# Middle pass of a four-layer convolution chain: convolution half a slot later, masks turned in its place, over-threshold rows first in the queue

**Profile.** How to read it: one execution, slowest core, us unless ns; L and a number is a source line. 1 busy time by engine, 2 the same in 40 slices (tenths; PEclk the granted TensorE clock), 3 DMA queues, 4 the chain that set the end, 5 groups by cost and what they waited for, 6 DMA issues and landing times. The chain is left out here.

```text
span 6744.5 us, 81301 instructions
## 1 busy us (share of the span) xinstructions
PE 5751.1 (85%) x26280; PEld 2916.3 (43%) x26280; DVE 3540.2 (52%) x6477; ACT 2787.6 (41%) x4163; POOL 2046.2 (30%) x2127
## 2 busy tenths in 40 slices
PE   7999999999999999999488898888988889886000
PEld 4544545444454544545244444444444444443000
DVE  5333333333333333333377777777777777775332
ACT  3111111111111111111266666666666666663677
POOL 2334333343333434333132223223332232321000
PEclk9999999999999999999799999999999999998555
DMA  1443434434344443434344445544455444543899
GB/s 53 114 107 99 121 95 115 105 100 120 95 116 104 104 117 97 119 99 107 107 119 126 130 124 138 138 125 129 124 138 138 125 130 124 138 119 95 369 425 400
DMA packets 1063852, 918.23 MB, mean 136 GB/s; under 512 B 976904, under 2 KB 981256, under 8 KB 981512
## 3 DMA queue, kind: packets, MB, share of 16 engines
q1 hardware_dynamic: 1063568, 914.48, 47.5%
HBM read 340.74 MB, written 338.69 MB: 101 GB/s over the span
## 5 line engine op out<-in xcount | busy, mean ns | idle before, releaser
L566 PE MATMUL p_tt<-tt_hi,p_xT_hi 128*128 128x512 f16 x4096 | 1553.7, 379 | 24.6 <-DMA p_xT_lo<-p_x_lo 19.3
L566 PE MATMUL p_tt<-tt_lo,p_xT_hi 128*128 128x512 f16 x4096 | 1553.5, 379 | 0.0
L566 PE MATMUL p_tt<-tt_hi,p_xT_lo 128*128 128x512 f16 x4096 | 1553.4, 379 | 0.0
L911 PE MATMUL p_f<-p_mask,p_blur 128*128 128x512 f32 x2048 | 972.9, 597 | 31.2 <-issue 26.0
L655 DVE SCALAR_TENSOR_TENSOR p_x<-p_tt,p_x 128x512 f32<-128x512 f32 x256 | 177.1, 692 | 1522.6 <-PE p_tt L566 1522.6
L917 PE MATMUL p_q<-p_sq,p_blur 128*128 128x512 f32 x2048 | 967.8, 595 | 1.7 <-ACT p_sq L999 1.4
L599 ACT ACTIVATE p_x_hi<-p_hat 128x512 f16<-128x512 f32 x256 | 161.1, 629 | 1939.4 <-DVE p_hat L673 1928.6
L873 POOL TENSOR_TENSOR p_mask<-p_mask,p_step 128x512 f32<-128x512 f32 x256 | 344.1, 1344 | 1579.8 <-DVE p_step L1124 1578.0
L566 PEld LDWEIGHTS p_tt<-tt_hi,p_xT_hi 128*128 128x128 f16 x4096 | 401.0, 98 | 507.2 <-DMA p_xT_lo<-p_x_lo 19.6
L1124 DVE SCALAR_TENSOR_TENSOR p_step<-p_var,p_step 128x512 f32<-128x512 f32 x512 | 340.1, 685 | 528.5 <-ACT p_var L990 528.3
L566 PEld LDWEIGHTS p_tt<-tt_hi,p_xT_lo 128*128 128x128 f16 x4096 | 401.0, 98 | 484.1 <-issue 1.4
(11 more groups left out here) (111 smaller groups left out, 9109.0 us busy)
## 6 DMA issues: line engine op xcount, KB each, us to landing
x_rows<-p_x SPq DMA_DIRECT2D x128, 1024.0 KB, 6.3
y_rows<-p_y SPq DMA_DIRECT2D x128, 1024.0 KB, 4.7
p_y<-y_rows SPq DMA_DIRECT2D x128, 1024.0 KB, 7.5
p_x<-x_rows SPq DMA_DIRECT2D x128, 1024.0 KB, 7.2
p_x<-in_x_dram SPq DMA_DIRECT2D x64, 1024.0 KB, 8.7
out_dram<-p_relu SPq DMA_DIRECT2D x64, 1024.0 KB, 9.2
p_xT_hi<-p_x_hi SPq DMA_TRANSPOSE x256, 2.4
p_xT_lo<-p_x_lo SPq DMA_TRANSPOSE x256, 2.5
```

The source lines that it names most:

```text
L566: last = nc.tensor.matmul(tt_ps[n % 2][:], a[:, k, :], group(b[:, k, :], n), start=(k == 0 and i == 0), stop=(k == BLOCKS - 1 and i == 2))
L911: last = nc.tensor.matmul(f_ps[o][:], blur[:, h, P * o:P * o + P], flat(part(mask, t.place(2), cg, h)), start=(h == 0), stop=(h == 1))
```

**Old kernel.**

| what | value |
|---|---|
| time, median of 3 | 6743.56 us |
| profiled execution: its time / its span | 6746.28 us / 6744.5 us |
| mean granted TensorE clock, whole span | 0.921 |
| middle pass, stretch from 4000 to 4960 us: slots | 22 |
| busy there: PE / DVE / ACT / POOL | 857.75 / 719.03 / 652.59 / 279.79 us |
| granted TensorE clock there | 0.93 |

**Reference program.**

```python
x = x + tt_matvec(gn(x))                 # layer 0: a tensor-train matrix over all 2048 features, + bias
x = x + relu(batchnorm(conv3x3(gn(x))))  # layer 1
m = clip(gn(x), 0, 1)                    # layer 2, per channel, 7x7 Gaussian blur
for _ in range(2):
    f = blur(m)
    w = exp(-10 * max(blur(m * m) - f * f, 0))
    m = w * f + (1 - w) * m
x = x + (m > 0.5)
x = x + relu(batchnorm(conv3x3(gn(x))))  # layer 3
```

**Change tried.** On TensorE, the first half of the convolution (two of four banks) moves behind the second channel half of iteration 1, and the transposes of the next mask take its place. ScalarE normalises one tile further ahead (t+2), late in the slot, and its relus are spread over the first half; it squares the second mask half and takes the first blur square of iteration 2 before it normalises x3. VectorE takes the statistics of the convolution a slot later (t-3), early in it, then clips the next mask, and only then makes the x3 sum; the low half of x3 comes before the last two units. SyncE turns the over-threshold mask first and stores y3 and its statistics a slot later. GpSimd's list stays as it was. The last slot is one further.

```diff
--- before.py
+++ after.py
@@ -813,9 +813,6 @@
             def slot(t):
                 f = t + 3
                 g = t + 4
-                if exists(g, tiles):
-                    need(sp, relu_done, t.times(1, 3))
-                    sp.dma_start(ys[:, g.place(2)].rearrange("p w k -> p (w k)"), y1_d[g.times(1)]).then_inc(y_in[g.place(2)], 16)
                 if exists(t - 1, tiles):
                     sp.wait_ge(over_done, t.times(2))
                     sp.sem_inc(turn_clear, 1)
@@ -823,6 +820,16 @@
                     sp.sem_inc(turn_clear, 1)
                     for o in range(2):
                         sp.dma_start_transpose(out=over_rows[:, :, o, :], in_=flat(over[:, o])).then_inc(over_in, 16)
+                if exists(t - 3, tiles):
+                    sp.wait_ge(y3_done, t.times(4, -8))
+                    sp.dma_start(y3_d[t.times(1, -3)], y3[:].rearrange("p w k -> p (w k)")).then_inc(y3_stored, 16)
+                if exists(g, tiles):
+                    need(sp, relu_done, t.times(1, 3))
+                    sp.dma_start(ys[:, g.place(2)].rearrange("p w k -> p (w k)"), y1_d[g.times(1)]).then_inc(y_in[g.place(2)], 16)
+                if exists(t - 3, tiles):
+                    sp.wait_ge(y3_stats, t.times(1, -2))
+                    sp.dma_start(stats_d[t.times(1, -3)], y_st[:].rearrange("p c s -> p (c s)")).then_inc(st_stored, 16)
+                if exists(t - 1, tiles):
                     sp.wait_ge(x3_done, t.times(2))
                 if exists(f, tiles):
                     sp.dma_start(xs[:, f.place(4)], x1_d[f.times(1)]).then_inc(x_in[f.place(4)], 16)
@@ -834,13 +841,8 @@
                     sp.sem_inc(turn_clear, 1)
                     for out, rows in ((x3T_hi, x3_hi), (x3T_lo, x3_lo)):
                         sp.dma_start_transpose(out=out[:], in_=rows[:].rearrange("p w k -> p (w k)")).then_inc(x3T_in, 16)
-                if exists(t - 2, tiles):
-                    sp.wait_ge(y3_done, t.times(4, -4))
-                    sp.dma_start(y3_d[t.times(1, -2)], y3[:].rearrange("p w k -> p (w k)")).then_inc(y3_stored, 16)
-                    sp.wait_ge(y3_stats, t.times(1, -1))
-                    sp.dma_start(stats_d[t.times(1, -2)], y_st[:].rearrange("p c s -> p (c s)")).then_inc(st_stored, 16)
-
-            slots(sp, slot, -3, 3, tiles - 5, tiles + 1)
+
+            slots(sp, slot, -3, 3, tiles - 5, tiles + 2)
             sp.wait_ge(x3_stored, 16 * tiles)
             sp.wait_ge(y3_stored, 16 * tiles)
             sp.wait_ge(st_stored, 16 * tiles)
@@ -920,10 +922,8 @@
 
             def conv(t, n):
 
-                if n >= 2 and exists(t + 3, tiles):
+                if exists(t + 3, tiles):
                     pe.wait_ge(mask_in, t.times(4, n + 13))
-                elif n < 2 and exists(t + 2, tiles):
-                    pe.wait_ge(mask_in, t.times(4, n + 9))
                 elif exists(t - 1, tiles):
                     pe.wait_ge(y3_done, t.times(4, n - 3))
                 if n == 0:
@@ -942,27 +942,23 @@
                 if cur:
                     unit(t, 0, 0, 0)
                     unit(t, 0, 0, 1)
+                if nxt:
+                    pe.wait_ge(xhat_done, t.times(1, 2))
+                    for j in range(4):
+                        if exists(t - 3, tiles):
+                            pe.wait_ge(y3_done, t.times(4, j - 11))
+                        else:
+                            need(pe, mask_in, t.times(4, j + 1))
+                        for k in range(CG):
+                            c = CG * (j // 2) + k
+                            last = nc.tensor.transpose(ps[j][:, P * k:P * k + P], xhat[:, HW * c + P * (j % 2):HW * c + P * (j % 2) + P], ident)
+                        last.then_inc(tr_mask, 1)
+                if cur:
+                    unit(t, 0, 1, 0)
+                    unit(t, 0, 1, 1)
                 if old:
                     conv(t - 2, 0)
                     conv(t - 2, 1)
-                if cur:
-                    unit(t, 0, 1, 0)
-                    unit(t, 0, 1, 1)
-                if nxt:
-
-                    pe.wait_ge(xhat_done, t.times(1, 2))
-                    for j in range(4):
-                        if old and j < 2:
-                            pe.wait_ge(y3_done, t.times(4, j - 7))
-                        elif exists(t - 3, tiles):
-                            pe.wait_ge(y3_done, t.times(4, j - 11))
-                        else:
-                            need(pe, mask_in, t.times(4, j + 1))
-                        cg, half = j // 2, j % 2
-                        for k in range(CG):
-                            c = CG * cg + k
-                            last = nc.tensor.transpose(ps[j][:, P * k:P * k + P], xhat[:, HW * c + P * half:HW * c + P * half + P], ident)
-                        last.then_inc(tr_mask, 1)
                 if cur:
                     unit(t, 1, 0, 0)
                     unit(t, 1, 0, 1)
@@ -1035,58 +1031,62 @@
                 f = t + 3
                 if cur:
                     fsquare(t, 0, 0, 0)
+                    weigh(t, 0, 0, 0)
                     fsquare(t, 0, 0, 1)
-                if nxt:
-                    normalise(t + 1)
-                if cur:
-                    weigh(t, 0, 0, 0)
-                if old:
-                    need(act, y3_stored, t.times(16, -32))
-                    need(act, y3_stats, t.times(1, -2))
-                    copy_y3(t - 2, 0)
-                if old:
-                    copy_y3(t - 2, 1)
-                if cur:
-                    weigh(t, 0, 0, 1)
-                    fsquare(t, 0, 1, 0)
                 if far:
                     act.wait_ge(y_in[f.place(2)], loaded(f, 2))
                     need(act, x2_done, f.times(1))
                     relu_y1(f, 0)
                     relu_y1(f, 1)
                 if cur:
+                    weigh(t, 0, 0, 1)
+                if far:
+                    relu_y1(f, 2)
+                    relu_y1(f, 3)
+                if cur:
+                    fsquare(t, 0, 1, 0)
                     square(t, 1, 0)
+                if far:
+                    relu_y1(f, 4)
+                if cur:
+                    weigh(t, 0, 1, 0)
                     fsquare(t, 0, 1, 1)
-                    weigh(t, 0, 1, 0)
                 if far:
-                    for c in range(2, C - 1):
-                        relu_y1(f, c)
+                    relu_y1(f, 5)
                 if cur:
                     weigh(t, 0, 1, 1)
                 if far:
-                    relu_y1(f, C - 1).then_inc(relu_done, 1)
+                    relu_y1(f, 6)
+                    relu_y1(f, 7).then_inc(relu_done, 1)
+                if old:
+                    need(act, y3_stored, t.times(16, -32))
+                    need(act, y3_stats, t.times(1, -2))
+                    copy_y3(t - 2, 0)
+                    copy_y3(t - 2, 1)
+                if cur:
+                    square(t, 1, 1)
+                    fsquare(t, 1, 0, 0)
                 if prv:
                     normalise_x3(t - 1)
                 if cur:
-                    fsquare(t, 1, 0, 0)
+                    fsquare(t, 1, 0, 1)
+                    weigh(t, 1, 0, 0)
+                if prv:
+                    high_x3(t - 1)
+                if cur:
+                    weigh(t, 1, 0, 1)
                 if old:
                     copy_y3(t - 2, 2)
                     copy_y3(t - 2, 3)
-                if cur:
-                    square(t, 1, 1)
-                    fsquare(t, 1, 0, 1)
                 if nxt:
                     square(t + 1, 0, 0)
                 if cur:
                     fsquare(t, 1, 1, 0)
-                    weigh(t, 1, 0, 0)
-                    weigh(t, 1, 0, 1)
-                if prv:
-                    high_x3(t - 1)
+                if exists(t + 2, tiles):
+                    normalise(t + 2)
                 if cur:
                     fsquare(t, 1, 1, 1)
                     weigh(t, 1, 1, 0)
-                if cur:
                     weigh(t, 1, 1, 1)
                 if nxt:
                     square(t + 1, 0, 1)
@@ -1139,12 +1139,25 @@
                 last.then_inc(over_done, 1)
 
             def slot(t):
-                cur, nxt, prv, far, old = (exists(t + k, tiles) for k in (0, 1, -1, 2, -2))
+                cur, nxt, prv, far, old = (exists(t + k, tiles) for k in (0, 1, -1, 2, -3))
                 f = t + 2
                 if cur:
+                    weighted(t, 0, 0, 0)
                     differences(t, 0, 0, 1)
-                    weighted(t, 0, 0, 0)
                     weighted(t, 0, 0, 1)
+                if old:
+                    dve.wait_ge(y3_done, t.times(4, -8))
+                    need(dve, st_stored, t.times(16, -48))
+                    for c in range(C):
+                        last = dve.bn_stats(y_st[:, c, :], y3[:, :, H * c:H * c + H])
+                    last.then_inc(y3_stats, 1)
+                if nxt:
```

(40 more changed lines are left out.)

**After the run.** About level: a run takes 0.3% less time than it did.

The changed kernel takes 6725.41 us (median of ten runs, 6719.86 to 6731.45) against 6745.99 us before (ten runs, 6742.79 to 6747.39): a ratio of 0.997, with a 95% interval of 0.9961 to 0.998. It is faster, by 20.6 us or 0.3%. The profiled execution spans 6718.1 us, 26.4 us less than that of before (it is the fastest of its ten; what follows is read from these two profiles). The mean granted clock rose from 0.921 to 0.936.

The account below looks back on a forecast made before the run. The prediction took one chain round the middle-pass slot as the bound: 43.6 us, taken as 44.4 us with a low-clock blur, 0.8 us more in each of 62 slots, about 50 us. Predicted 6790 us, range 6620 to 6870.

Parts of the forecast that it names:

- the slot of before: Middle pass before the change: a slot lasts 43.6 us, taken as 960 us over 22 slots.
- The slot of after: Middle pass after the change: a slot of 44.4 us, 0.8 us more in each of 62 slots, about 50 us.
- The chain, as the prediction had it: Middle pass: one chain through VectorE, GpSimd, ScalarE and the remaining units runs round the slot and sums to 43.6 us.
- the 8.6 us by which the convolution moves: TensorE: the transposed x3 rows get half a slot more, about 8.6 us, so the 4.25 us wait should go.
- another 1 us or so: TensorE at the start of a slot: a blur begun at a low clock delays the chain by about 1 us.
- strongest way to the other side: ScalarE and GpSimd steps overlap more than counted: slot 41 us, kernel about 6582 us; chance of faster overall 0.31.

**Why the time fell by so little, and where the prediction was wrong.**

**What holds the slot.** A slot is the work on one tile. The change does away with TensorE's wait of 4.25 us for the transposed x3 rows, once a slot, and with the half-speed convolution behind it. Nearly all of that is given back, because GpSimd updates the second half of the mask only after the root of the x3 statistics, the change moved those statistics behind the weighting, and ScalarE now squares that half before it normalises x3. So statistics, root, update, square, normalising, high half and low half stand one behind the other, and at their end TensorE waits up to 3.8 us for a bank. This is the main cause of the small gain, and the runs show it: with GpSimd's two steps exchanged, and nothing else, the kernel took 6556.51 us instead of 6725.41; with the normalising put back ahead of the square, and nothing else, 6571.13 us. The first took 3.9 us out of this chain and the second 1.5 us, as was expected of each. In the time the first gave less than that (a slot of 41.1 us instead of 43.8), as 1.1 us went back into VectorE's weighting, and the second gave more (41.2 us), as TensorE's clock no longer fell at the start of a regular slot.

**The step that failed: the slot of before.** The prediction compared two lengths of a slot. For the kernel after it had 44.4 us, and 44.07 was measured. For the kernel before it had 43.6 us, from 22 occurrences in a stretch of 960 us, and there 44.37 us was measured. A stretch that is no whole number of slots long can hold 22 occurrences of a slot of 44.37 us; the division is wrong by up to one slot in 22. The distance between one step and the same step 60 slots later has no such error. With 44.37 for before, the same sum for after says no change in the slots, not 0.8 us more in each. That is some 48 of the 65 us by which the forecast of 6790 us missed, and it is what turned the sign. The slot of after, 0.33 us too long, and the ends of the pass are smaller parts.

**The chain, as the prediction had it.** Its order is the one that the timeline shows, with the mask update behind the root and the normalising behind the square. Its sum was 43.6 us without a low clock; the regular slots of after take 43.8 us, of which 1.1 us is the low clock. So the sum was 0.9 us too long. From the end of the x3 statistics to the freed bank it had 18.7 us and 18.23 were measured; the other 0.4 us lie in VectorE's part of the slot. That 44.4 us came so near to 44.07 is in part luck: the sum was too long, while the clock was taken at 0.8 us and the turn of the loop at nothing. The prediction also calls the 8.6 us by which the convolution moves half a slot; they are a fifth of one, and they were enough for the rows.

**The clock.** The prediction put "another 1 us or so" on a blur begun at a low clock; 1.1 us was measured. The granted clock was 0.54 over 3.4 us behind a gap of 3.66 us, near the lower of the two levels; with the normalising put back the gap was 1.70 us in regular slots and the clock stayed full. Behind a gap of 3.66 us it did not always fall: in four of 60 slots of the changed kernel it stayed full, and those took 42.6 us.

**What the prediction left out.** The turn of the loop: VectorE idles some 3 us there. Before, it idled up to 2.5 us as well, but the slots at a turn were at most some 0.5 us longer than the mean. After, the pause stands on the chain, and every fourth slot is longer, mostly 45.6 to 46.4 us. With half as many turns the kernel took 6712.85 us, but of the 14.1 us that its slots gained 10.8 us came where the clock stayed full, so that this run does not price the pauses. And the ends of the pass: the last slots are 11.8 us shorter, while the fill at the start is 4.0 us longer. In the last slots the turning of the last over-threshold mask, now first in the queue, is 5.4 us shorter; no run changed the queue alone.

**The other side named.** The prediction's strongest way to the other side, a slot of 41 us from more overlap on ScalarE and GpSimd, did not come. It came when either of those two engines' order was changed, 41.1 and 41.2 us.

**What to carry to other kernels.**

When a wait is scheduled away, follow the new lists round the whole slot, above all the engine whose list did not change: moving one step on VectorE left GpSimd's order as it was, and what had been in good order became a wait of 5.4 us on ScalarE. Take the length of a period from the distance between equal steps many periods apart, not from a count in a window; here that error was as large as the effect. Where steps are pulled forward on one engine, see what runs beside them on the other engine that reads the same memory, and where the loop turns. Before a gain is put down to an edit, see in which periods it came: with half as many turns, most of it came in slots with another clock.

**What the hardware showed that was not expected.**

A weighting on VectorE that takes 0.69 us ended 0.54 us after GpSimd's update beside it had ended, 1.1 us late. The turn of a loop with a long body left VectorE idle for up to 2.5 us before and up to 3.3 us after, and this was seen in the length of slots only where the pause stood on the chain. Behind the same gap of 3.66 us TensorE's granted clock was low in most slots and full in four of 60, in one and the same kernel, and a slot with a full clock was 1.2 us shorter.
